# Self-attention over two chunks of keys with a running maximum, scores in pairs of row halves, and a ring of banks for ScalarE's jobs

## The diff under test

1. The loop goes over 8 rounds (chunk of keys, group of heads), 4 steps of 128 keys each: all four groups on the first chunk, then all four on the second. The first chunk's weights use the first chunk's maximum, the second chunk's the maximum of both. The first chunk's output is taken out (`first_out`), multiplied on GpSimd by the exponential of the difference of the maxima (`fade`), and added to the second's ahead of the division.
2. Two heads' operands stand in row halves (rows 0 to 62 and 64 to 126, spread with a row stride of 4). A unit of scores is two matmuls, one in each half, to two banks, and one maximum over 128 x 1024. The unused rows of the two tiles are filled with zeros by GpSimd.
3. PSUM: two pairs of banks for the scores and what else VectorE and a few others take, a ring of three banks for weights, turned maxima, values, context keys, the joint weights and the first outputs, which ScalarE takes, and one bank for the output.
4. Before the loop 8 units (16 matmuls) of scores are made. The second chunk's projection, sum and norm come after the first chunk's keys; its values, the context keys and values and the joint weights move into the loop. The clock-keeping matmuls ahead of the loop go.

```diff
-J_BANKS, T_BANKS, PV_BANK = (2, 3, 1), (4, 5, 6, 7), 0
+SLOTS, W_BANKS, RING, PV_BANK = ((0, 1), (6, 7)), (2, 3, 4), (4, 2, 3), 5
+ROUNDS = NC * NG
+AHEAD = 8
+ROWS_TURN, JOINT_STEPS, CONTEXT_STEPS, VALUE_STEPS = 20, (12, 14), (7, 9), (2, 4, 6, 8)
...
             def sa_scores(u):
-                nc.tensor.matmul(job_bank(("scores", u)), qm[0:MAX_ROW, g, hp, s, i * P:(i + 1) * P],
-                                 ka[0:MAX_ROW, 2 * g + s, h * CH:(h + 1) * CH], start=True,
-                                 stop=True).then_inc(sa_job_full, 1)
+                for e in range(2):
+                    rows = slice(e * HALF, e * HALF + MAX_ROW)
+                    last = nc.tensor.matmul(ps[:, job_banks(("scores", u))[e], :], qm[rows, g, e, s, i * P:(i + 1) * P],
+                                            ka[rows, DB * g + s, c * CH:(c + 1) * CH], start=True, stop=True)
+                last.then_inc(sa_job_full, 1)
...
+            for step in range(STEPS):
+                for s in range(DB):
+                    sa_weights(step, s)
+                if step + AHEAD < len(UNIT):
+                    sa_scores(step + AHEAD)
+                if step in VALUE_STEPS:
+                    values(1, i)
+                if step in CONTEXT_STEPS:
+                    (context_keys, context_values)[k](1)
+                if step in JOINT_STEPS:
...
+                if step > LAG and step % ATTENDED == ATTENDED - 1:
+                    for earlier in range(step - LAG - 1, step - LAG - 1 + ATTENDED):
+                        sa_attend(earlier)
+                if (step + AHEAD) % QB == 0 and (step + AHEAD) // QB <= ROUNDS:
+                    sa_turn_maxima((step + AHEAD) // QB - 1)
...
             def sa_maximum(u):
-                nc.vector.tensor_reduce(negmax_half[:, h, g, n:n + 1], job_bank(("scores", u)),
+                nc.vector.tensor_reduce(negmax_half[:, c, g, at:UNITS:DB * OB], ps[:, first:first + 2, :],
                                         AX.X, ALU.max, negate=True).then_inc(sa_job_taken, 1)
...
+            def fade_first(g):
+                nc.gpsimd.tensor_tensor(drop[:, g], negmax_g[:, g].bitcast(F32), negmax_half[:, 0, g].bitcast(F32),
+                                        ALU.subtract).then_inc(fade_step, 1)
...
+                    last = nc.gpsimd.tensor_tensor(rows[:, e], rows[:, e],
+                                                   by[:, e].unsqueeze(3).to_broadcast([P, OB, DB, DV]), ALU.mult)
...
+            for n in range(NP):
+                nc.gpsimd.memset(ka[:, n].bitcast(F32), 0.0).then_inc(fills_made, 1)
```

More of the change, by code:

```diff
@@ L246, in build @@
[L246 to L251, removed]
+        ROUND = [(c, g) for c in range(NC) for g in range(NG)]
+        UNIT = [(r, s, i) for r in range(ROUNDS) for s in range(DB) for i in range(OB)]
@@ new lines, in build @@
+        JOBS = [("scores", u) for u in range(QB)] + [("turn", 1)]
+        JOBS += [("scores", u) for u in range(QB, LEAD)] + [("keys", 1)] + [("scores", u) for u in range(LEAD, AHEAD)]
+        RING_JOBS = [("maxima", 0)]
+        for step in range(STEPS):
+            RING_JOBS += [("weights", DB * step), ("weights", DB * step + 1)]
+            if step + AHEAD < len(UNIT):
+                JOBS.append(("scores", step + AHEAD))
+            if step in VALUE_STEPS:
+                RING_JOBS.append(("values", VALUE_STEPS.index(step)))
+            if step == CONTEXT_STEPS[0]:
+                RING_JOBS.append(("context", 0))
+            if step == CONTEXT_STEPS[1]:
+                JOBS.append(("context", 1))
+            if step in JOINT_STEPS:
+                RING_JOBS.append(("joint", JOINT_STEPS.index(step)))
@@ L266, in build @@
[L266 to L271, removed]
+            if (step + AHEAD) % QB == 0 and (step + AHEAD) // QB <= ROUNDS:
+                RING_JOBS.append(("maxima", (step + AHEAD) // QB - 1))
@@ new lines, in build @@
+            if step % QB == QB - 1 and 0 < step // QB < ROUNDS - 2:
+                r = step // QB - 1
+                (RING_JOBS if r < NG else JOBS).append(("out", r))
+        JOB = {job: j for j, job in enumerate(JOBS)}
+        RING_JOB = {job: j for j, job in enumerate(RING_JOBS)}
+        LAST_OUTS = [("out", r) for r in range(ROUNDS - 3, ROUNDS)]
+        TAKEN = {job: j for j, job in enumerate([job for job in JOBS if job[0] in ("scores", "rows", "out")] + LAST_OUTS)}
+        SIDE = {job: j for j, job in enumerate([job for job in RING_JOBS if job[0] in ("maxima", "out")])}
@@ new lines, in build, with job_banks, ring_bank @@
+        OUT_BANKS = {("out", ROUNDS - 3): SLOTS[0][0], ("out", ROUNDS - 2): SLOTS[0][0], ("out", ROUNDS - 1): W_BANKS[2]}
+        def job_banks(job):
+            return SLOTS[JOB[job] % len(SLOTS)]
+        def ring_bank(job):
+            return RING[RING_JOB[job] % len(RING)]
+        CTX_KEY_BANK = (6, ring_bank(("context", 0)))
+        CTX_VALUE_BANK = (7, job_banks(("context", 1))[0])
+        KEY_BANKS = (W_BANKS[0:2], job_banks(("keys", 1)))
+        SA_VALUE_BANKS = ([W_BANKS[i // 2] for i in range(QB)], [ring_bank(("values", i)) for i in range(QB)])
@@ L693, in _, with free_slot @@
             for o in range(DB):
-                project(w_sa[:, 1], 0, o, k_full[0])
-            pe.wait_ge(xh_ready[1], 2)
-            turn_rows(1)
+                project(w_sa[:, 1], 0, o, KEY_BANKS[0][o], k_full[0])
+            pe.wait_ge(out_taken[1], DB)
             modulation_rows(3)
-            pe.wait_ge(sq_low, DB)
-            values(0, 0)
+            for k in range(2):
+                project_out(1, 2 * k)
             modulation_turn(3)
-            def next_job(job):
-                if JOB[job] >= len(J_BANKS):
-                    pe.wait_ge(sa_job_taken, JOB[job] - len(J_BANKS) + 1)
+            def free_slot(job):
+                if JOB[job] < len(SLOTS):
+                    return
+                kind, n = before = JOBS[JOB[job] - len(SLOTS)]
+                if before in TAKEN:
+                    pe.wait_ge(sa_job_taken, TAKEN[before] + 1)
+                if kind == "turn":
+                    pe.wait_ge(xT_ready[1], 2 * DB)
+                if kind == "keys":
+                    pe.wait_ge(k_low[1], DB)
+                if kind == "context":
+                    pe.wait_ge(vtx_step, 2)
@@ new lines, in free_bank @@
+            def free_bank(job):
+                if RING_JOB[job] < len(RING):
+                    return
+                kind, n = before = RING_JOBS[RING_JOB[job] - len(RING)]
+                if kind == "weights":
+                    pe.wait_ge(sa_exp_done, n + 1)
+                if before in SIDE:
+                    pe.wait_ge(sa_side_taken, SIDE[before] + 1)
+                if kind == "values":
+                    pe.wait_ge(v_taken[1], n + 1)
+                if kind == "context":
+                    pe.wait_ge(ktx_step, 4)
+                if kind == "joint":
+                    pe.wait_ge(joint_ready, n + 1)
@@ new lines, in sa_scores, with sa_turn_maxima @@
+                for e in range(2):
+                    rows = slice(e * HALF, e * HALF + MAX_ROW)
+                    last = nc.tensor.matmul(ps[:, job_banks(("scores", u))[e], :], qm[rows, g, e, s, i * P:(i + 1) * P],
+                                            ka[rows, DB * g + s, c * CH:(c + 1) * CH], start=True, stop=True)
+                last.then_inc(sa_job_full, 1)
+            def sa_turn_maxima(r):
+                c, g = ROUND[r]
+                free_bank(("maxima", r))
+                if c == 0:
+                    pe.wait_ge(sa_job_taken, TAKEN["scores", (r + 1) * QB - 1] + 1)
+                    src = negmax_half[:, 0, g]
+                else:
+                    pe.wait_ge(sa_max_joined, g + 1)
+                    src = negmax_g[:, g]
+                nc.tensor.transpose(ps[0:UNITS, ring_bank(("maxima", r)), 0:P], src.bitcast(F32),
+                                    ident).then_inc(sa_side_full, 1)
@@ new lines, in sa_weights @@
+            def sa_weights(step, s):
+                r, kb = step // QB, step % QB
+                c, g = ROUND[r]
+                n = step * DB + s
+                if kb == 0 and s == 0:
+                    pe.wait_ge(sa_max_in[r % 2], 16 * (r // 2 + 1))
+                free_bank(("weights", n))
+                at = c * CH + kb * P
+                nc.tensor.matmul(ps[:, ring_bank(("weights", n)), :].rearrange("p (e n) -> p e n", e=2),
+                                 ka[:, DB * g + s, at:at + P], qm[:, g, :, s, :], start=True,
@@ L731, in sa_weights @@
                                  stop=True).then_inc(sa_st_full, 1)
             def sa_attend(step):
-                g, kb = step // TB, step % TB
-                pe.wait_ge(sa_exp_done, (step + 1) * 2)
-                if kb == 0 and g > 0:
-                    pe.wait_ge(sa_pv_taken, g)
+                r, kb = step // QB, step % QB
+                c, g = ROUND[r]
+                pe.wait_ge(sa_exp_done, (step + 1) * DB)
+                if kb == 0:
```

(141 more changed lines are left out.)

461 lines of the change are left out of this document (188 added, 273 removed).

## The computation

```python
xn = ada_ln(x, t_emb, ln1_g, ln1_b, aff1_w, aff1_b)
Q = (xn @ qw + qb).reshape(B, L, 16, 16)      # K, V alike
scores = einsum('bqhd,bkhd->bhqk', Q, K) / sqrt(16)
out = einsum('bhqk,bkhd->bqhd', softmax(scores), V).reshape(B, L, 256)
x = x + out @ ow + ob                         # self-attention
x = x + mha(x, u, u, ...)                     # on 64 context tokens
x = x + ffn(ada_ln(x, ...))
```

## The kernel as it stood

| | |
|---|---|
| median of 3 runs | 179.31 us |
| the profiled execution, its own time | 179.29 us |
| its span, first to last instruction of the slowest core | 177.5 us |
| busy: TensorE / weight loads | 162.7 us / 109.1 us |
| busy: VectorE / ScalarE / GpSimd | 108.2 us / 80.8 us / 37.0 us |
| chain that ended last | TensorE 76%, VectorE 11%, DMA 5%, ScalarE 4% |
| spans of the 8 cores | 172.6 to 177.5 us |

### Profiler output for the unedited kernel

How to read it: one execution, slowest core, us unless ns; L and a number is a source line. 1 busy time by engine, 2 the same in 40 slices (tenths; PEclk the granted TensorE clock), 3 DMA queues, 4 the chain that set the end, 5 groups by cost and what they waited for, 6 DMA issues and landing times.

```text
span 177.5 us, 3378 instructions; the slowest of 8 cores (172.6 to 177.5 us)
## 1 busy us (share of the span) xinstructions
PE 162.7 (92%) x1349; PEld 109.1 (61%) x1349; DVE 108.2 (61%) x254; ACT 80.8 (46%) x168; POOL 37.0 (21%) x53
## 2 busy tenths in 40 slices
PE   6668989898999999899999999999899985899994
PEld 2234465486876876468874555655455573478993
DVE  1841998366338478297989878797620144492780
ACT  6003423572372328122346576675688532602820
POOL 1220359400002011027781010000420190014000
PEclk9999999999999999999999999999999999699999
DMA  6799992000000002889949245000000000000001
GB/s 75 249 320 311 287 325 111 0 4 4 0 0 4 2 0 61 177 199 213 197 95 268 69 99 227 6 1 0 0 5 0 0 6 2 4 0 0 0 4 59
DMA packets 5536, 15.00 MB, mean 84 GB/s; under 512 B 1072, under 2 KB 1680, under 8 KB 5008
## 3 DMA queue, kind: packets, MB, share of 16 engines
q1 hardware_dynamic: 5152, 12.61, 26.6%
q0 software_dynamic: 288, 2.10, 3.7%
q10 hardware_dynamic: 80, 0.07, 0.5%
HBM read 9.74 MB, written 0.26 MB: 56 GB/s over the span
## 4 chain that ended last, share of the span: by engine, by line
PE 76%; DVE 11%; DMA 5%; ACT 4%; issue 2%; SPq 0%; DVEq 0%; ACTq 0%
PE ps L715 8%; PE ps L739 8%; PE ps L729 8%; PE ps L504 7%; DMA w_ada<-in_w_ada 5%; PE ps L577 4%; PE ps L967 4%; PE ps L586 4%; PE ps L977 3%; DVE negmax_half L1177 3%; PE ps L567 2%; PE ps L550 2%; PE ps L558 2%; PE ps L763 2%; PE ps L594 2%
## 5 line engine op out<-in xcount | busy, mean ns | idle before, releaser
L1177 DVE TENSOR_REDUCE negmax_half<-ps 128x1 f32<-128x512 f32 x64 | 40.3, 684 | 9.2 <-PE ps L715 9.0
L1437 ACT ACTIVATE probs<-ps 128x512 f32<-128x512 f32 x64 | 33.3, 603 | 14.8 <-PE ps L729 14.4
L715 PE MATMUL ps<-ka,qm 96*128 96x512 f32 x64 | 24.5, 447 | 0.8 <-issue 0.7
L729 PE MATMUL ps<-qm,ka 97*128 97x512 f32 x64 | 21.4, 421 | 0.0
L739 PE MATMUL ps<-probs,w_ada 128*32 128x256 f32 x256 | 17.1, 385 | 0.0
L715 PEld LDWEIGHTS ps<-ka,qm 96*128 96x128 f32 x64 | 12.0, 188 | 7.5 <-DVE negmax_half L1177 3.8
L350 POOL TENSOR_TENSOR rstd<-spread,minus_half 128x4 f32<-128x4 f32 (+1 forms) x6 | 5.2, 867 | 48.5 <-DVE spread L1020 34.4
L729 PEld LDWEIGHTS ps<-qm,ka 97*128 97x128 f32 x64 | 10.7, 189 | 4.8 <-issue 2.8
L1315 ACT ACTIVATE qkT<-ps,small 128x512 fp32r<-128x512 f32 x8 | 5.5, 686 | 13.7 <-PE ps L504 13.7
L739 PEld LDWEIGHTS ps<-probs,w_ada 128*32 128x32 f32 x256 | 6.7, 109 | 7.3 <-ACT probs L1437 3.2
L1325 ACT ACTIVATE probs<-ps 128x512 f32<-128x512 f32 x16 | 8.3, 602 | 5.3 <-PE ps L542 5.3
(11 more groups left out here) (172 smaller groups left out, 280.0 us busy)
## 6 DMA issues: line engine op xcount, KB each, us to landing
ka<-qkT SPq DMA_DIRECT2D x24, 128.0 KB, 2.4
w_ada<-in_w_ada SPq DMA_DIRECT2D x4, 512.0 KB, 10.8
qm<-probs SPq DMA_DIRECT2D x12, 128.0 KB, 2.5
x_tok<-in_x SPq DMA_DIRECT2D x2, 512.0 KB, 8.4
w_sa<-in_w_sa SPq DMA_DIRECT2D x1, 1024.0 KB, 17.1
w_ca<-in_w_ca SPq DMA_DIRECT2D x1, 1024.0 KB, 19.6
xT<-in_w POOLq DMA_DIRECT2D x1, 1024.0 KB, 7.1
xh<-in_w POOLq DMA_DIRECT2D x1, 1024.0 KB, 5.8
```

Of the source, the lines that this page charges most:

```text
L715: nc.tensor.matmul(job_bank(("scores", u)), qm[0:MAX_ROW, g, hp, s, i * P:(i + 1) * P], ka[0:MAX_ROW, 2 * g + s, h * CH:(h + 1) * CH], sta ...
L729: nc.tensor.matmul(ps[:, T_BANKS[u % len(T_BANKS)], :].rearrange("p (e n) -> p e n", e=2), ka[0:MAX_ROW + 1, 2 * g + s, kb * P:(kb + 1) * ...
L1177: nc.vector.tensor_reduce(negmax_half[:, h, g, n:n + 1], job_bank(("scores", u)), AX.X, ALU.max, negate=True).then_inc(sa_job_taken, 1)
L1437: nc.scalar.activation(to, ps[:, T_BANKS[u % len(T_BANKS)], :], ACT.Exp, scale=SCALE).then_inc(sa_exp_done, 1)
```

## Expected

TensorE and VectorE were taken as both nearly full around the loop, with TensorE net 6 us less and VectorE 5 us less before a 1 us merge. Loop end near 135.5 us against 141.3; 179.3 - 5.5 = 173.8 us, range 169.5 to 179.5.

## Timing with the edit

Slower: a run takes 13.7% more time than it did.

The changed kernel takes 204.18 us (median of 4 runs, 203.21 to 205.35), the kernel before 179.19 us beside it: a ratio of 1.137, 95% interval 1.133 to 1.142. It is slower by 25 us, far outside the predicted range. Medians here are over all runs of a kernel; ratios leave out runs in which the cores of one die ran at a lower clock or which took over 1.5% longer than the kernel's fastest. The profiled execution of the changed kernel took 204.25 us, its span is 202.4 us.

A forecast was written before the change was run, and what follows sets the result against it.

The forecast's parts named there:

- The pairs overlap and save 7.5 us of TensorE: Loop scores: half-height neighbours in opposite row halves overlap, so 32 pairs save about 32 x 0.235 = 7.5 us of TensorE.
- The loop stays near 50 to 52 us: Loop: about 4 us of moved-in TensorE work and two more turns a step keep it near 50 to 52 us.
- The loop starts 7 us earlier, near 84 us: Loop start: needs only the first chunk's maxima; first scores near 71 us instead of 74.8 put it near 84 us.
- The tail is barely touched: Behind the loop: 36 us of tail follow, which the change barely touches.
- ScalarE nearly as full as TensorE, three banks instead of four: Loop: exponentials 33.5 us plus side jobs about 10 us, so ScalarE needs about 44 us of some 50.
- The forecast's way to the slow side: Loop: TensorE waits for exponentials on three shared banks; 1.85 us a step, loop 59 us, time 182 us; slower 0.17.
- VectorE 5 us less: Maxima: 64 of 684 ns become 32 of about 1216 ns, 38.9 us for 43.8; the merge adds about 1 us.

## Looking back

### Why the prediction was wrong

The forecast was 173.8 us, 5.5 us faster; measured were 204.18 us against 179.19 us. The main cause is the loop over the steps of 128 keys: 67.0 to 70.3 us where the kernel before takes 49.5 us, because work was moved into it whose place ahead of it gave little back, the pairs of half-height scores saved nothing, and TensorE waits there for banks and for other engines. Its start is no earlier, and the part behind it is 4 to 5 us longer. With the three things repaired that stall or slow TensorE (full-height scores, filling matmuls ahead of the loop, and GpSimd's wide splits delayed), the kernel still took 194.5 us with a 65 us loop at an almost unbroken full clock. So about 10 us are stalls and clock, and about 15 us are work and waits of TensorE inside the loop.

- **"The pairs overlap and save 7.5 us of TensorE": wrong, and the first step to fail.** It was read from 96 half-height matmuls that run in batches of one shape, with the loads hidden. In the loop every pair stands between full-height matmuls (and 8 of the 32 pairs stand ahead of the loop). A pair in halves took 0.43 us on the chain, two full-height ones 0.47 us, and the full-height pair behind halves took 0.66 us instead of 0.47 us where it waited for no bank. The trace shows the load of the other shape starting only as the running matmuls end (the weight loader sat idle 0.24 to 0.38 us ahead of it); with full-height scores the same load starts under them. At an unbroken clock, and with the splits delayed, the loop's 48 matmuls of scores took 10.5 us in halves and 11.7 us at full height, but the work behind them took that back: the moved-in stretches 8.5 us against 7.2 us, and the whole loop 65.7 us in halves against 65.0 us at full height. The gain of 7.5 us was a loss of 0.7 us. By the Trainium skill, "TensorEngine Tiling (Array Packing)", Key Properties, a change of the tiling mode (not of the tile alone) drains the engine. The trace agrees: 0.66 us behind the change, 0.47 us without it.
- **"The loop stays near 50 to 52 us": off by 17 to 20 us.** The moved-in values, context and joint work was taken at 4 us; it is eight stretches of about 1.06 us, 8.5 us. Halving it shortened the loop by 2.9 us, so all of it is worth about 5.8 us (an estimate, twice the half); the rest of its time would go to waits. Waits were put at nothing on the way to the forecast. TensorE's idle time in the loop rose from 0.9 us to 6.3 us, and to 5.0 us with the splits delayed; by the trace it waits there for VectorE's and ScalarE's steps of the maxima, for ScalarE's copies of the moved-in results and of rows turned early, and for the merged output; waits for a bank come on top, inside the matmuls' own time. The part after the last scores takes 18.3 us for eight steps at full clock; before it was 16.4 us for eleven.
- **"The loop starts 7 us earlier, near 84 us": it started at 91.1 us on the slowest core, as before (91.4 us).** The first scores came at 74.0 us and not at 71, behind a row of DMA issues of about 0.6 us each and a landing that took 3.95 us; over the eight cores they stand at 71.3 to 74.0 us, before at 71.0 to 74.8 us. Then TensorE and VectorE took turns through eight wide maxima and the second chunk's norm, and on seven cores the clock fell: the projection of the second chunk's keys took 5.3 us, 3.7 us at full clock. Even at full clock the way from the first scores to the loop was 15.1 us against 16.6 us, though TensorE's busy time in it fell from 16.6 to 10.2 us: the moved work and the clock-keeping matmuls had stood where TensorE now waits. Filling matmuls brought this way to 15.2 us on all cores, from 17.1 us on most, but with them alone the kernel took 203.7 us, since on three cores the clock fell at the loop's start instead.
- **"The tail is barely touched": wrong by 4 to 5 us, and not seen at all.** The division of the last outputs now reads both operands from SBUF (before, one was PSUM), and it met GpSimd's wide splits of a weight, of 1.9 and 4.5 us. The last two small products took 3.28 us together instead of 0.36 us, two earlier ones 1.66 us. TensorE stood still for 3.1 us and 1.9 us, and on most cores its clock fell behind that. With the two splits moved behind the last division alone the kernel took 197.6 us, 6.5 us less. The kernel before has its own control: there the split ran from 141.48 to 146.0 us, and two products with a PSUM operand at 142.59 us took 0.36 us. The Trainium skill, "SBUF — State Buffer", SBUF: two separate sides, says that VectorE (with two SBUF inputs) and a GpSimd operation that reads SBUF hold a shared pair of ports exclusively, for a whole instruction. The trace agrees: the two products, begun at 162.63 us, ended at 165.91 us, 0.2 us after the split.
- **"ScalarE nearly as full as TensorE, three banks instead of four": its work was about as forecast, its weight small.** ScalarE was busy for 42 us in the loop (forecast 44 us), but of 67 us and not of 50, while TensorE was busy for 62 us. With half of every exponential left out the loop was 1 to 2 us shorter. The forecast's way to the slow side named this wait, with a loop of 59 us and 182 us in all; it is a small part of what made the kernel slow, and no run had a fourth bank.
- **"VectorE 5 us less": the 38.9 us came (38.7 us), the saving didn't.** The 43.8 us of before is a sum of durations that overlap; their union was 40.3 us, so 1.6 us were saved. And VectorE was not what the loop waited for: it idled 21.2 us for scores.

What fills the 15 us can be laid side by side on two cores with the granted clock at 1.00 through the loop: core 1 of the kernel before, and core 6 of the kernel with the three repairs. Each matmul is counted from the end of the one before it, from the first weights to the end of the last product.

| TensorE's time in the loop | before | three repairs | more |
|---|---|---|---|
| moved-in values, context, joint weights | 0 us | 7.2 us | 7.2 us |
| weights (64 matmuls), with waits for banks | 16.7 us | 19.5 us | 2.8 us |
| turned outputs and turned maxima | 1.8 us | 3.7 us | 1.9 us |
| scores (44 and 48 matmuls) | 12.5 us | 11.7 us | -0.8 us |
| products with the values | 16.0 us | 16.0 us | 0 us |
| the rest | 2.1 us | 2.5 us | 0.3 us |
| idle | 0.9 us | 4.9 us | 4.0 us |
| in all | 50.0 us | 65.4 us | 15.4 us |

This is a reading of two traces. By runs only two parts are measured: half of the moved-in work (2.9 us) and half of the exponentials (1 to 2 us). No run took the merge away or gave the ring its fourth bank back.

### What to carry to other kernels

A throughput read from a batch of equal matmuls doesn't hold where shapes alternate: here a half-height pair among full-height matmuls has to be priced with its neighbours, whose loads it brings into the open. Before work is moved out of the stretch ahead of a loop, ask what else fills that stretch: here it was full of TensorE work, but what bounds it without that work is DMA, VectorE and the turns between engines. Without 6.4 us of it (the moved work and the clock-keeping matmuls) the stretch was 1.5 us shorter, the clock fell in it on seven of eight cores, and the loop paid for most of the work. When an operand moves from PSUM to SBUF, look what GpSimd does at that moment: here it cost 6.5 us with the clock that fell behind the stalls.

### What the runs showed of the hardware

- Half-height pairs between full-height matmuls: 0.43 us for two times 512 columns, and 0.19 us more for the full-height pair behind them. Full height: 0.47 us and nothing more. A full-height pair behind sixteen matmuls of 128x32 took 0.66 to 0.67 us as well, in the kernel before too. In batches of one shape the half-height matmuls took 74 ns each for 256 columns.
- Two 128x64 VectorE products with both inputs in SBUF took 3.28 us beside a 4.5 us GpSimd instruction, 0.36 us without it, and 0.36 us beside it with one input in PSUM.
- The same program on cores of one chip spread from 194.0 to 202.4 us: TensorE's idle gap of 1.9 us near the loop's end was followed by a fallen clock on five cores (0.66 in 150 to 160 us on core 2) and not on three. With filling matmuls ahead of the loop, the fall there went away on five cores and on three came at the loop's start (0.67 in 90 to 100 us on core 1).
